# A decoder layer on one core: the next self attention begins before the cross attention ends, the experts' stage in pieces between its quads

## The diff under test

Queries and keys of the next sequence's first group (`project_qk`, `swap_pairs`) are made in the last slots of the cross attention, from inputs loaded when its scores are done. The cross attention's last residual sum, its layer norm and the experts' stage are cut into pieces that stand at fixed places in the quads of the next sequence (`if b and u == ...`); in one shared PSUM bank `fb`, and in separate banks for the last sequence, where they run as one chain. The base product and the low-rank product are added by VectorE separately. In every quad, heads 2 and 3 are turned and copied in the next quad (`u - 1`), with three quads' buffers (`PTQ = 3`), and the denominators of a pair of quads are made together in the second half of bank `dn`. The store of the last sequence's output and the load of the next x come behind the context's loads. Buffers of the self attention are laid out ahead of those of the experts' stage.

```diff
+PTQ = 3
+F_PIECES = ["T0", "T1", "G", "B0", "B1", "H", "L0", "L1"]
...
-            pt = sb("pt", [P, 2 * QH4, 384], stack=st)
+            pt = sb("pt", [P, PTQ * QH4, 384], stack=st)
...
-        pj, s_bank, s_turn, s_den = bank[0], [sp4[:, j, :] for j in range(QH4)], bank[1], bank[2]
+        pj, s_bank, s_turn, fb = bank[2], [sp4[:, j, :] for j in range(QH4)], bank[1], bank[0]
...
         # SyncE, at the end of a sequence
-                sp.wait_ge(sc_mm, (b + 1) * NHB * NSL)
+                if b + 1 < nb:
+                    sp.wait_ge(sc_mm, (b + 1) * NHB * NSL)
+                    sp.dma_start(xt[:, :, :], x_t[b + 1]).then_inc(xt_ld, 16)
+                    first_weights()
+                sp.wait_ge(pv_mm, (b + 1) * NHB * NSL)
                 sp.dma_start(wgat[:, :, :], wga).then_inc(f_ld, 16)
...
-                first_weights()
-                sp.wait_ge(f_base, at(b, 1, 1))
-                sp.dma_start(xt[:, :, :], x_t[b + 1]).then_inc(xt_ld, 16)
...
         # ScalarE, quads
                     quad_exps(u, 0)
+                    if b and u == 2:
+                        take_f_turned(b - 1, 1)
+                    if b and u == 6:
+                        take_f_heads(b - 1)
+                    if u:
+                        take_turned(u - 1, 2)
                     quad_exps(u, 1)
...
+                    if u:
+                        take_turned(u - 1, 3)
+                    quad_exps(u, 2)
                     take_turned(u, 0)
-                    quad_exps(u, 2)
+                    quad_exps(u, 3)
...
                     take_turned(u, 1)
-                    quad_exps(u, 3)
-                    take_turned(u, 2)
                     take_context(u, 0)
-                    take_turned(u, 3)
...
         # VectorE, quads
+                    if b and u == 1:
+                        ln_finish(b - 1, 1)
+                    if b and u == 4:
+                        f_add(b - 1, "B", 0)
+                    if b and u == 6:
+                        f_add(b - 1, "L", 0)
+                    if b and u == 7:
+                        ln_finish(b - 1, 2)
...
+                    if b and u == 3:
+                        f_choose(b - 1)
+                    if b and u == 4:
+                        f_weigh(b - 1)
...
         # TensorE, quads
                 for u in range(NQ):
+                    if u:
+                        turn_head(u - 1, 2)
+                    if ahead and e == 0:
+                        project_qk(t + m + 1, 0, (0, 1, 2))
+                    elif ahead:
+                        swap_pairs(t + m + 1)
+                    if b and u == 2:
+                        f_turn(b - 1, 1)
+                    if b and u == 3:
+                        f_gate(b - 1, 1)
+                    if b and u == 4:
+                        f_base(b - 1, 0, (2, 3))
+                    if b and u == 5:
+                        f_base(b - 1, 1, (0, 1))
+                    if b and u == 6:
+                        f_heads(b - 1)
+                    if u:
+                        turn_head(u - 1, 3)
...
                     turn_head(u, 0)
                     if u:
-                        weigh_quad(u - 1, 1)
+                        weigh_quad(u - 1)
...
                     turn_head(u, 1)
-                    turn_head(u, 2)
                     if u + 1 < NQ:
                         score_quad(u + 1)
-                    turn_head(u, 3)
...
         # TensorE, end of the cross attention
+                    if b + 1 < nb and g in (NSL * NHB - 1, NSL * NHB):
+                        project_qk((b + 1) * NM, g - (NSL * NHB - 1), range(DC))
+                run_job(*LAST_JOBS[0])
+                if b + 1 < nb:
+                    swap_pairs((b + 1) * NM)
+                run_job(*LAST_JOBS[1])
```

More of the change, by code:

```diff
@@ L567, in _ @@
                             split_weight(m * SA_W + k)
-                pool.wait_ge(xt_ps, at(b, 2 * TB, TB))
+                pool.wait_ge(x_ld, at(b, 32, 32))
+                for tb in range(TB):
+                    nc.gpsimd.tensor_tensor(xres[:, tb, :], xres[:, tb, :], bos[:, :], ALU.add).then_inc(bias_ok, 1)
+                pool.wait_ge(xt_ps, at(b, TB, TB))
                 for tb in range(TB):
@@ L685, in _ @@
                         take_heads(m - 1)
+                    if b and u == 0:
+                        deviation(b - 1, 1)
+                    if b and u == 1:
+                        take_f_turned(b - 1, 0)
+                    if b and u == 6:
+                        deviation(b - 1, 2)
+                take_turned(NQ - 1, 2)
+                take_turned(NQ - 1, 3)
                 take_heads(NM - 1)
@@ L808, in layernorm, with f_choose, step, last @@
                                             ALU.subtract, ALU.mult).then_inc(ln, 1)
+            def f_choose(b):
+                fv = [0]
+                def step(ins):
+                    ins.then_inc(f_v, 1)
+                    fv[0] += 1
+                def last():
+                    dve.wait_ge(f_v, at(b, N_FV, fv[0]))
+                dve.wait_ge(f_act, 5 * b + 3)
+                for tb in range(TB):
+                    step(nc.vector.max(top8[:, tb, :], glh[:, tb, 0:NE]))
+                last()
+                for tb in range(TB):
+                    step(nc.vector.max_index(idx8[:, tb, :], top8[:, tb, :], glh[:, tb, 0:NE]))
+                last()
+                step(nc.vector.tensor_copy(idxf[:, :, :], idx8[:, :, :]))
+                step(nc.vector.tensor_tensor(dv21[:, :], top8[:, :, 1], top8[:, :, 0], ALU.subtract))
+                assert fv[0] == 6
@@ new lines, in f_weigh, with step, last @@
+            def f_weigh(b):
+                fv = [6]
+                def step(ins):
+                    ins.then_inc(f_v, 1)
+                    fv[0] += 1
+                def last():
+                    dve.wait_ge(f_v, at(b, N_FV, fv[0]))
+                dve.wait_ge(f_e, at(b, 1, 1))
+                step(nc.vector.tensor_scalar(den1[:, :], e21[:, :], 1.0, None, ALU.add))
+                last()
+                step(nc.vector.reciprocal(p1[:, :], den1[:, :]))
+                last()
+                step(nc.vector.tensor_scalar(p1s[:, :], p1[:, :], LORA_SCALING, None, ALU.mult))
+                last()
+                step(nc.vector.tensor_tensor(p2s[:, :], e21[:, :], p1s[:, :], ALU.mult))
+                last()
+                iota = cst[:, C_IOTA:C_IOTA + NE]
+                for tb in range(TB):
+                    for gk, ps, k in ((g1, p1s, 0), (g2, p2s, 1)):
+                        step(nc.vector.tensor_scalar(gk[:, tb, :], iota, idxf[:, tb, k:k + 1], ps[:, tb:tb + 1],
+                                                     ALU.is_equal, ALU.mult))
+                last()
+                step(nc.vector.tensor_tensor(gate[:, :, :], g1[:, :, :], g2[:, :, :], ALU.add))
+                last()
+                for tb in range(TB):
+                    step(nc.vector.tensor_tensor(hg[:, tb, :].rearrange("p (e r) -> p e r", r=RANK),
+                                                 glh[:, tb, NE:GA].rearrange("p (e r) -> p e r", r=RANK),
+                                                 gate[:, tb, :].unsqueeze(2).broadcast_to([P, NE, RANK]), ALU.mult))
+                assert fv[0] == N_FV, fv
@@ L810, in _, with output_stats, residual_stats @@
+            def output_stats(b):
+                for tb in range(TB):
+                    dve.wait_ge(freed, ring(b, "O", NP - 1, NHD - 2 + tb) + RING + 1)
+                    ln_stats(tb)
+                ln_aggr(b, 1)
+            def residual_stats(b):
+                for tb in range(TB):
+                    dve.wait_ge(f_dve, 4 * b + 3 + tb)
+                    ln_stats(tb)
+                ln_aggr(b, 2)
             for b in range(nb):
@@ L866, in _ @@
                 turn_products(0, 0)
+                if b:
+                    add_output(b - 1, 0)
                 turn_products(0, 1)
@@ L974, in normalize @@
                     nc.vector.tensor_tensor(orw[:, n % 2, :], mbank[:, S:2 * S], orw[:, n % 2, :], ALU.mult).then_inc(nm_ok, 1)
-                layernorm(b, 0, lambda tb: dve.wait_ge(s_res, at(b, 2, tb + 1)), lambda: job_low("K", 0, 0))
+                for tb in range(TB):
+                    dve.wait_ge(s_res, at(b, 2, tb + 1))
+                    ln_stats(tb)
+                ln_aggr(b, 0)
+                job_low("K", 0, 0)
+                ln_finish(b, 0)
                 job_low("K", 0, 1)
@@ L1015, in _ @@
-                last()
-                for tb in range(TB):
-                    step(nc.vector.max(top8[:, tb, :], lg[:, tb, :]))
-                last()
-                for tb in range(TB):
-                    step(nc.vector.max_index(idx8[:, tb, :], top8[:, tb, :], lg[:, tb, :]))
-                last()
-                step(nc.vector.tensor_copy(idxf[:, :, :], idx8[:, :, :]))
-                step(nc.vector.tensor_tensor(dv21[:, :], top8[:, :, 1], top8[:, :, 0], ALU.subtract))
```

(131 more changed lines are left out.)

327 lines of the change are left out of this document (143 added, 184 removed).

## What the kernel has to compute

```python
def reference(x, ctx, ...):
    x = layernorm(x + self_attention(x, Wq, bq, Wk, bk, Wv, bv, Wo, bo))     # rope on Q and K, causal softmax
    x = layernorm(x + cross_attention(x, ctx, Wq, bq, Wkv, bkv, Wo, bo))     # softmax over 1601 keys
    logits = x @ gate_W.T
    top_vals, top_idx = top_k(logits, 2)
    gate = zeros(N, 28).at[rows, top_idx].add(softmax(top_vals))
    h = einsum('nd,erd->ner', x, lora_A) * (gate * 2)[:, :, None]
    return layernorm(x + x @ base_W.T + einsum('ner,eor->no', h, lora_B))
```

## Where the time went without the edit

| what | before |
|---|---|
| time, median of 3 runs | 2927.25 us (2918.7 to 2929.63) |
| the profiled execution's own time | 2911.91 us |
| its span | 2910.1 us |
| mean granted TensorE clock | 0.977 |
| PE (TensorE matmul) busy | 2707.1 us, 93% |
| DVE (VectorE) busy | 2076.5 us, 71% |
| ACT (ScalarE) busy | 1956.8 us, 67% |
| POOL (GpSimd) busy | 1654.4 us, 57% |

### Profiler output for the unedited kernel

How to read it: one execution, slowest core, us unless ns; L and a number is a source line. 1 busy time by engine, 2 the same in 40 slices (tenths; PEclk the granted TensorE clock), 3 DMA queues, 4 the chain that set the end, 5 groups by cost and what they waited for, 6 DMA issues and landing times.

```text
span 2910.1 us, 60485 instructions
## 1 busy us (share of the span) xinstructions
PE 2707.1 (93%) x20528; PEld 2495.1 (86%) x20528; DVE 2076.5 (71%) x4140; ACT 1956.8 (67%) x4168; POOL 1654.4 (57%) x1678
## 2 busy tenths in 40 slices
PE   6889999999889999999889999999988999999996
PEld 4688989898569999999757999999976899999995
DVE  3478787878447878787844877777865587878785
ACT  3477676767457777676745877777756577777674
POOL 3279898966215656565711656656552275656563
PEclk8899999999999999999999999999989999999998
DMA  5446565622421212121231122212133121212112
GB/s 170 151 145 218 179 207 181 212 72 73 149 64 38 102 45 102 44 102 45 102 130 47 56 77 66 81 59 88 58 135 95 43 88 44 101 46 92 55 55 102
DMA packets 97919, 285.10 MB, mean 98 GB/s; under 512 B 9936, under 2 KB 18256, under 8 KB 94416
## 3 DMA queue, kind: packets, MB, share of 16 engines
q1 hardware_dynamic: 97616, 281.24, 28.3%
HBM read 237.16 MB, written 44.04 MB: 97 GB/s over the span
## 4 chain that ended last, share of the span: by engine, by line
PE 59%; ACT 5%; issue 5%; DVE 4%; POOL 3%; DMA 1%; DVEq 0%; ACTq 0%; POOLq 0%; SPq 0%
PE bank L1061 34%; PE dn L1061 12%; PE sp L1061 9%; ACT ph L739 2%; POOL kept_s L534 2%; PE bank L1127 1%; ACT sp L744 1%; PE sp L1229 1%; DVE sua L960 1%; PE sp L1308 1%; DVE mcol L941 1%; POOL orw L553 1%; ACT kept_s L721 0%; POOL ol L557 0%; PE sp L1221 0%
## 5 line engine op out<-in xcount | busy, mean ns | idle before, releaser
L534 POOL TENSOR_TENSOR kept_s<-kept_s,mrow 128x512 f32<-128x512 f32 (+1 forms) x896 | 1065.4, 1219 | 574.7 <-ACT mrow L729 574.5
L952 DVE TENSOR_TENSOR pl<-sp,ph 128x512 fp32r<-128x512 f32 (+1 forms) x896 | 576.5, 643 | 61.0 <-ACT sp L744 59.3
L739 ACT ACTIVATE ph<-kept_s 128x512 fp32r<-128x512 f32 (+1 forms) x896 | 534.1, 596 | 46.9 <-POOL kept_s L534 42.2
L744 ACT ACTIVATE sp<-kept_s 128x512 f32<-128x512 f32 (+1 forms) x896 | 506.1, 565 | 4.2 <-DVE sua L960 4.2
L1061 PE MATMUL dn<-ph,vh 128*128 128x256 f32 (+1 forms) x1664 | 491.3, 295 | 2.2 <-DVE pl L952 1.8
L1061 PE MATMUL dn<-ph,vl 128*128 128x256 f32 (+1 forms) x1664 | 472.9, 284 | 0.0
L1061 PE MATMUL dn<-pl,vh 128*128 128x256 f32 (+1 forms) x1664 | 472.4, 284 | 0.0
L960 DVE TENSOR_TENSOR sua<-sp,sua 128x512 f32<-128x512 f32 (+1 forms) x640 | 399.8, 625 | 0.0
L721 ACT ACTIVATE kept_s<-bank 128x512 f32<-128x512 f32 x384 | 228.5, 595 | 225.5 <-PE bank L1061 223.8
L721 ACT ACTIVATE kept_s<-sp 128x512 f32<-128x512 f32 x384 | 228.6, 595 | 182.9 <-PE sp L1061 178.7
L1061 PEld LDWEIGHTS dn<-ph,vh 128*128 128x128 f32 (+1 forms) x1664 | 318.7, 192 | 10.2 <-DVE pl L952 3.4
(11 more groups left out here) (145 smaller groups left out, 6658.3 us busy)
## 6 DMA issues: line engine op xcount, KB each, us to landing
wqx<-wq SPq DMA_DIRECT2D x128, 512.0 KB, 3.4
wox<-wo SPq DMA_DIRECT2D x64, 1024.0 KB, 4.9
wk<-wk SPq DMA_DIRECT2D x32, 512.0 KB, 3.3
wvx<-wv SPq DMA_DIRECT2D x16, 1024.0 KB, 6.6
raw<-in_ctx_t SPq DMA_DIRECT2D x48, 200.0 KB, 2.5
wqk<-in_ws SPq DMA_DIRECT2D x17, 513.0 KB, 4.0
raw<-in_wq_in SPq DMA_DIRECT2D x32, 256.0 KB, 4.0
wq<-hib SPq DMA_DIRECT2D x32, 256.0 KB, 2.0
```

Source lines behind the costliest of these rows:

```text
L534: nc.gpsimd.tensor_tensor(kept_s[:, n % 2, i:z, :], kept_s[:, n % 2, i:z, :], mrow[:, n % 2, :].unsqueeze(1).broadcast_to([P, z - i, S]), ...
L739: nc.scalar.activation(ph[:, k % PH, 0:cols], src, ACT.Exp, scale=XSCALE).then_inc(ph_ok, 1)
L744: nc.scalar.activation(pbank[k % 2][:, 0:cols], src, ACT.Exp, scale=XSCALE).then_inc(pr_ok, 1)
L952: nc.vector.tensor_tensor(pl[:, k % PH, 0:cols], src, ph[:, k % PH, 0:cols], ALU.subtract).then_inc(pl_ok, 1)
```

## Timing with the edit

Change in run time: +0.77%.

The changed kernel takes 2940.34 us (median of 11 runs, 2935.99 to 2945.16) against 2918.61 us for the kernel before in the same sessions: the ratio is 1.0077 (95% interval 1.0065 to 1.0089). It is slower by 0.8%; faster by 1.8% had been forecast. (The forecast started from 2927 us, the median of only three executions of the kernel before.) The profiled execution of the changed kernel took 2945.16 us, its span is 2943.4 us.

The account below looks back on a forecast made before the run. TensorE was taken to order everything at each boundary: 76.6 us of work plus 4 us idle makes about 80.5 instead of 98 us, 17.5 less at three boundaries, 52 in all, so 2927 becomes 2875 us, range 2850 to 2902.

Parts of the forecast that it names:

- harmless, even as a help: Quads after a boundary: turned exps copied half a quad later, TensorE having more to do while it waits; 4 us idle allowed.
- the 52 forecast: Three boundaries between sequences: each stretch of 98 us becomes about 80.5 us, 17.5 us less, so 52 us in all.
- The boundary's idle time was to go: From cross attention's end to next first scores: TensorE busy 26.14 of 34 us; remaining work goes between the next quads.
- The projection of the first queries and keys: Cross attention's end: projection (3.69 us) and swap move into 9.3 us of idle TensorE, costing next to nothing.
- TensorE's work in the quads was to grow to 76.6 us: Quads after a boundary: 57.0 us of TensorE work plus 19.6 us moved from the boundary gives 76.6 us.
- The logits did get their full clock back: Experts' stage: logits took 5.19 us at a low clock; boundary work shrinks some 1.7 us when the clock no longer drops.
- Idle time of 4 us: Boundary and following quads: 4 us of TensorE idle time allowed instead of 7, as VectorE and ScalarE have room.
- the forecast, with the output projections: Self attention of a later sequence: the forecast's stretch of about 80.5 us, from 98 us, left out the output projections.
- From the first sequence nothing was expected: First sequence's quads: they also wait for the context and the weights being split, so no gain was expected.
- The rival: 24 quads after boundaries: ScalarE's and VectorE's strict order stalls TensorE 3 us more each, 72 us, 2947 us; chance 0.03 slower.

## Review

### Why the prediction was wrong

The main cause of the measured loss is the new order of turns and copies within the quads: heads 2 and 3 of a quad are turned and copied only in the next quad. The forecast counted this as harmless, even as a help. Put alone into the kernel before, it costs 45 us (ratio 1.0146, 1.0117 to 1.0175), 26 of them in the first sequence. The early start that came with it brings 22 us on top of that, not the 52 forecast, and the sum is the 22 us that the changed kernel loses. In the other order the parts are different: the early start alone, with all turns in their own quad, changed the time by 4 to 7 us for the worse (ratio 1.0015, 0.9999 to 1.0031), and the late turns cost 16 us on top. So two things went wrong: the late turns cost time in themselves, and with or without them the early start did not bring its 52 us.

- The boundary's idle time was to go. This was right: 33 us from the last output job to the next first scores became 0.4 us, three times.
- The projection of the first queries and keys was to cost next to nothing in the cross attention's end. Nearly right: the three cross attentions that hold it grew by 2.2, 3.9 and 1.4 us, and the last, which holds none, by 1.3.
- TensorE's work in the quads was to grow to 76.6 us. With the 7.1 us of output projections, which lay outside that sum, this is 83.7 us, and 85.2 were measured. The logits did get their full clock back (3.7 instead of 5.2 us), but other matmuls lost it.
- Idle time of 4 us was allowed for boundary and quads together. This is the step that failed: it was 19.1 us in the third sequence. Three such misses are 45 of the 52 us. The argument was that busy shares of ScalarE and VectorE left room, and that later copies gave TensorE more to do while it waits. But each engine keeps its program's order, and a step put between exps and turns is waited for, whatever the engine's share: 15.1 of the 19.1 us are waits for the copies to `pt`. Three causes were found:
  - Two layer norms stand between exps, with four table loads a sequence: 10 us less in all when an exp that needs no load stood for the square root.
  - Two copies stand behind the next quad's first exps: 15 us less in all when they stood one step ahead.
  - The second group's weights were loaded only when the cross attention's last job was done, as their load stood in SyncE's program behind another that waits for it: a wait of 2.5 to 4.6 us in the trace. This was not run by itself.

  Behind the two longest of these waits in the second sequence, 4.63 and 3.42 us, the clock was 0.50 and 0.52. With all three taken away the kernel took 2886.6 us, and the self attention of a later sequence 88.9 us at a clock of 1.00, where the forecast, with the output projections, comes to 87.6. The parts do not add up singly: with the copies already one step ahead, the table loads and the weights' load together are worth 38 us, of which only 10 were seen when the table loads were taken out alone. How the other 28 divide between the load and a clock that stays up only when all waits are short is open.
- From the first sequence nothing was expected. It took 26 us more, the larger part of the loss. It has no experts' pieces, so the order of the quads is all that is new there: 124.5 us with that order alone, 106.2 with the turns put back into their own quad in the changed kernel, 98.5 before. Of the 18 us that putting the turns back gave, the place of ScalarE's copies accounts for only 4 to 6. The rest, by elimination, is TensorE's order: it made the value products and whole projections behind the first exps instead of in the time between scores and exps. So ScalarE's waits for the context, which the first sequence has and the later ones have not, became waits of TensorE (for `pt` and the exps together 24.6 us instead of 8.9). This last link is read from the traces; no run took the context's waits away. That the projections were gathered, and that the value products moved, was not tried apart either. The last 7.7 us (106.2 against 98.5) are not explained by a run: 3.8 lie in the first quad, which now holds the v projection, and 3.8 in the last one with the output projections.
- The rival, that the strict order of ScalarE and VectorE stalls TensorE by 3 us more in each of the 24 quads behind a boundary and gives 2947 us, was given a chance of 3%. In kind it is what happened in the later sequences, but with 15 us in 8 quads, 45 in all and not 72. That the time still came close to 2947 us is in part luck: 26 us came from the first sequence, where this rival had nothing.

Adding up busy times could not show this. When 10 us of the experts' matmuls were left out of each of three self attentions, the time changed by 1 us, within its uncertainty: the clock fell from 0.93 to 0.87 and the waits grew.

### What to carry to other kernels

When a serial stage is cut up and put between the steps of another, cost it by what each in-order engine then does between its two neighbouring steps, not by the room in its share: look first for table loads, for loads issued behind one that still waits for something else, and for work that leaves the time between a product and its first use. Change the order of the loop and the overlap in separate kernels; here one hid what the other was worth. And if leaving out a tenth of the busiest engine's work does not change the time, look at its waits and its granted clock in that stretch before making its work smaller.

### What the runs showed of the hardware

Waits of TensorE can be paid twice. In a stretch of 100 us with 13.6 us of idle TensorE the granted clock was 0.92 and 704 matmuls were busy 86.93 us; with 8.9 us idle it was 1.00 and they were busy 80.03 us. In the changed kernel it was 0.93, and with 10 us of its work left out and the waits kept 0.87. Full clock is 2.4 GHz and the lower level 1.2, so these are means of both: in the second sequence the clock was 1.00 in the last 3.27 us of work before a wait of 4.63 us, and 0.50 in the 5.49 us of work behind it. The Trainium skill says in TensorE: Matmul & The Clock Gate (Part 1: The HAM clock gate) that the throttled state is the default and activity releases it; these stretches agree.

A table load took 1.28 us. It began 0.01 us after the activation ahead of it had ended, and the activation behind it began 1.30 us after the load's start. The Trainium skill, ScalarE: Activation LUTs (What ACT_TABLE_LOAD costs), adds a drain of about 1.38 us to such a load; this trace does not show one. Taking four loads out of a sequence's quads shortened it by 3.7 to 6.1 us, against 5.1 us of loads.
